# Relative-position attention: row blocks in the order of widths 4, 3, 1, 2 and two outgoing score buffers

### What is the reference?

```python
def _skew(QEr):
    B, H, R, C = QEr.shape
    padded = jnp.pad(QEr, ((0, 0), (0, 0), (0, 0), (1, 0)))
    return padded.reshape(B, H, C + 1, R)[:, :, 1:, :]

QEr = jnp.einsum('bhsd,ld->bhsl', q, Er_s)
Srel = _skew(QEr)
QK = jnp.einsum('bhsd,bhtd->bhst', q, k)
attn = (QK + Srel) / math.sqrt(dh)
attn = jnp.where(causal[None, None], attn, -jnp.inf)
attn = jax.nn.softmax(attn, axis=-1)
out = jnp.einsum('bhst,bhtd->bhsd', attn, v)
```

### What was edited?

The order of the four widths in each group becomes 4, 3, 1, 2. `rel_out` has two buffers in place of four; as steps of different width now share one, ACT waits for both halves of the store of two steps before, where it waited for its own half of four steps before. Through `ORDER` the sizes of the other rings follow: `rel_out` is 4 and 3 blocks wide per head (before 4, 1, 3, 2), and the four buffers of `scores` and `probsT` are 4, 4, 3, 3 wide (before 4, 4, 2, 2).

```diff
-    ORDER = (3, 0, 2, 1)
+    ORDER = (3, 2, 0, 1)
...
-    NO, NI = 4, 4
+    NO, NI = 2, 4
...
                     if later(b * STEPS + a - NO + 1):
-                        act.wait_ge(rel_stored[a % NO][half], (b * (STEPS // NO) + a // NO) * 16).then_inc(apart_act, 1)
+                        for h in range(half, 2):
+                            act.wait_ge(rel_stored[a % NO][h], (b * (STEPS // NO) + a // NO) * 16).then_inc(apart_act, 1)
```

### What does the profiler show before the change?

The page is one execution under the profiler, slowest core; times in us unless marked ns, Lnnn a source line. Parts: engine busy times, 40 slices in busy tenths (PEclk is TensorE's granted clock), DMA queues, the critical chain, the costliest instruction groups (busy, mean ns, idle before and its releaser), DMA issues. The chain is left out here.

```text
span 3678.1 us, 66973 instructions
## 1 busy us (share of the span) xinstructions
PE 3092.3 (84%) x17078; PEld 1569.9 (43%) x17185; DVE 2460.8 (67%) x7484; ACT 2174.6 (59%) x2906; POOL 1134.9 (31%) x1290
## 2 busy tenths in 40 slices
PE   5999998787688888759968888888379999974997
PEld 3344442333333333226635555555234444323665
DVE  4777776888677788652227777878867777766331
ACT  1777777665399899931116666676537777760111
POOL 4444441000566565211123333331242322111232
PEclk8999999999799999969988989998589999996998
DMA  5322430000533343110039989997041222112342
GB/s 153 91 74 71 97 77 13 24 1 5 155 99 99 94 124 104 33 54 0 0 88 317 303 280 295 305 319 264 3 108 42 51 67 48 36 36 97 87 103 57
DMA packets 212159, 392.90 MB, mean 107 GB/s; under 512 B 24633, under 2 KB 76985, under 8 KB 211657
## 3 DMA queue, kind: packets, MB, share of 16 engines
q1 hardware_dynamic: 168777, 296.38, 29.1%
q10 hardware_dynamic: 36864, 83.90, 6.1%
q0 software_dynamic: 6144, 8.39, 1.4%
HBM read 189.88 MB, written 96.47 MB: 78 GB/s over the span
## 5 line engine op out<-in xcount | busy, mean ns | idle before, releaser
L515 DVE CUSTOM_DVE_ANT_0 A_sums<-A_ring_ps,A_bias 128x512 bf16<-128x512 f32 x1536 | 1034.3, 686 | 397.2 <-PE A_ring_ps L322 366.4
L576 ACT ACTIVATE A_probs<-A_p_ps 128x1024 f32<-128x1024 f32 x768 | 779.3, 1016 | 237.9 <-PE A_p_ps L337 168.0
L322 PE MATMUL A_ring_ps<-A_k_stack,A_q_stack 96*128 96x512 bf16 x1536 | 574.5, 391 | 98.2 <-DVE A_maxima L515 28.5
L567 ACT ACTIVATE A_p_ps<-A_biasT 128x1024 f32<-128x1024 bf16 (+1 forms) x512 | 525.7, 1027 | 48.5 <-ACT A_probs L576 1.2
L337 PE MATMUL A_p_ps<-A_q_stack,A_k_stack 99*128 99x512 bf16 x1536 | 463.6, 383 | 33.4 <-ACT A_p_ps L567 27.8
L353 PE MATMUL A_oT_ps<-A_probs,A_v_aug 128*17 128x512 f32 x3072 | 409.8, 605 | 13.3 <-DVE A_o_tok L411 12.2
L322 PEld LDWEIGHTS A_ring_ps<-A_k_stack,A_q_stack 96*128 96x128 bf16 x1536 | 147.6, 97 | 604.7 <-DVE A_maxima L515 373.8
L1165 DVE CUSTOM_DVE_ANT_0 A_scores<-A_qk_ps,A_rel_in 128x384 f32<-128x384 f32 (+3 forms) x512 | 232.1, 485 | 83.0 <-PE A_qk_ps L1049 73.2
L1072 PE MATMUL A_t_ps<-ident,A_scores 128*128 128x128 f32 x1280 | 228.9, 301 | 58.3 <-DVE A_probsT L1155 49.4
L1220 ACT ACTIVATE A_rel_out<-A_rel_ps 128x1024 f32<-128x1024 f32 (+3 forms) x256 | 180.2, 704 | 146.7 <-PE A_rel_ps L1038 144.3
L1155 DVE COPY A_probsT<-A_t_ps 128x384 f32<-128x384 f32 (+3 forms) x512 | 228.9, 484 | 55.8 <-PE A_t_ps L1072 48.4
(11 more groups left out here) (345 smaller groups left out, 5277.1 us busy)
## 6 DMA issues: line engine op xcount, KB each, us to landing
A_k_stack<-A_parts SPq DMA_DIRECT2D x192, 256.0 KB, 5.0
A_q_stack<-A_parts SPq DMA_DIRECT2D x192, 256.0 KB, 5.5
A_rel_dram<-A_rel_out ACTq DMA_DIRECT2D x64, 512.0 KB, 5.2
A_rel_in<-A_rel_dram SPq DMA_DIRECT2D x64, 512.0 KB, 5.5
A_rel_dram<-A_rel_out ACTq DMA_DIRECT2D x64, 384.0 KB, 4.7
A_rel_in<-A_rel_dram SPq DMA_DIRECT2D x64, 384.0 KB
A_ctxT<-in_ctxT SPq DMA_DIRECT2D x32, 512.0 KB, 6.4
A_mask_in<-in_mask SPq DMA_DIRECT2D x64, 256.0 KB, 4.4
```

The source lines that it names most:

```text
L322: nc.tensor.matmul(bank(*turn)[:, :], q_stack[0:KS, a_par, j * GH + i, t * P:(t + 1) * P], k_stack[0:KS, a_par, j * GH + i, :], start=True ...
L515: nc.vector.tensor_tensor_reduce(out=sums[:, i % NX, :], in0=bank("p1", s * GH + i)[:, :], in1=bias[:, t, :], scale=-1.0, scalar=3.4028235 ...
L567: nc.scalar.activation(p2_ps[half][:, :, :], turned, ACT.Copy).then_inc(seeded, 1)
L576: nc.scalar.activation(probs[:, s % 2 * 2 + half, :, :], p2_ps[half][:, :, :], ACT.Exp).then_inc(exp_done, 1)
```

### How long did it take before?

| what | value |
|---|---|
| median of 3 runs | 3671.83 us (3661.88 to 3672.77) |
| profiled execution, its own time | 3679.84 us |
| its span in the profile | 3678.1 us |
| mean granted TensorE clock | 0.925 of full speed |
| PE busy | 3092.3 us (84%) |
| DVE busy | 2460.8 us (67%) |
| ACT busy | 2174.6 us (59%) |
| POOL busy | 1134.9 us (31%) |

### What happened to the run time?

Run time stayed within half a per cent, down by 0.35%.

| kernel | median us | ratio to before, 95% interval |
|---|---|---|
| before (8 runs) | 3666.75 (3659.83 to 3672.77) | |
| changed (8 runs) | 3658.14 (3647.74 to 3660.62) | 0.9965 [0.9951, 0.9978] |

The change gains 0.35%, 0.22% to 0.49%; of 3666.75 us that is 13 us by the ratio, and 8.6 us by the two medians. The profiled execution of the kernel before (3679.84 us) lies above all of its eight runs, so the two spans (3678.1 and 3658.8 us) differ by more than the kernels do; sizes are taken from the ratios, and the traces say where.

A forecast was written before the change was run, and what follows sets the result against it. PE, busy 89%, was taken as nearest to the limit, kept idle mostly by DVE. The order's 20 us gain less 4 us for the buffers gave -16 us, so 3656 us, range 3628 to 3694.

The forecast's parts named there:

- The gain of the order: PE's wait for DVE's copy that frees the transposes' PSUM, about 47 us: nearly half to come back, some 20 us.
- The step as forecast: DVE's copies plus score passes per step: 4.9 us against 2.8 us before, 3.9 us for every pair after.
- The price of the two buffers: ACT waiting for stores before reusing an outgoing buffer: only late ones felt, 4 us including the slower filling.
- the 6.4 us: Time ACT leaves a store before needing its buffer: 3 x 2.48 us less a copy of 1.03 us.
- The way to the other side: Stores and loads of widths 4 and 3 burst, ACT loses about 1 us per group: 3700 us; slower had chance 0.28.
- The DMA engines at 0.94: DMA share in the layer before, at 310 GB/s; a burst on engines already that busy was to delay landings.

### Why the prediction came out right, and what was wrong in it

The time was forecast as 3656 us, 16 us less than the 3671.83 us of the kernel before that were known then (the order to gain 20, the two buffers to cost 4). The kernel took 3658.14 us with a ratio of 0.9965 [0.9951, 0.9978], 13 us less by the ratio. The direction and the opposite signs of the two terms held. Both terms were too small (27 us or more where 20 were forecast, 14 us or more where 4 were), and what they missed nearly cancelled: that the total came so near is luck.

**The main cause.** At each step DVE copies the probabilities of the step two back and makes the scores of the present one. With the order 4, 1, 3, 2 these widths add up to 7 in one step and to 3 in the next; with 4, 3, 1, 2 always to 5. It is this pairing two steps apart that gains. With two buffers the order 4, 1, 3, 2 took 1.002 of the time before, 4, 3, 1, 2 took 0.9965, and 4, 2, 1, 3, also even, took 0.9964 (3656.81 us). With the old four buffers 4, 2, 3, 1, as uneven as before, stayed at 0.9998 [0.9988, 1.0008]. In the whole layer's trace before, DVE stood idle ahead of its wide copies and hardly ever ahead of the narrowest:

```profile
L1155 DVE COPY A_probsT<-A_t_ps 128x512 f32<-128x512 f32 x128 | 82.5, 683 | 28.1 <-PE A_t_ps L1072 28.0
...
L1155 DVE COPY A_probsT<-A_t_ps 128x384 f32<-128x384 f32 x128 | 65.2, 550 | 22.6 <-PE A_t_ps L1072 18.1 <-issue 4.1
...
L1155 DVE COPY A_probsT<-A_t_ps 128x128 f32<-128x128 f32 x128 | 31.8, 284 | 0.3
```

With the new order these waits are 2.8, 8.2 and 19.5 us:

```profile
L1155 DVE COPY A_probsT<-A_t_ps 128x512 f32<-128x512 f32 x128 | 82.7, 684 | 2.8 <-PE A_t_ps L1072 2.0
...
L1155 DVE COPY A_probsT<-A_t_ps 128x384 f32<-128x384 f32 x128 | 65.4, 551 | 8.2 <-PE A_t_ps L1072 7.2
...
L1155 DVE COPY A_probsT<-A_t_ps 128x128 f32<-128x128 f32 x128 | 32.9, 286 | 19.5 <-PE A_t_ps L1072 14.5 <-issue 5.0
```

That the pairing gains through DVE's work is the likeliest reading, but it was not shown apart from PE's. PE has nearly the same pairs: ahead of its relative scores of width 4 it made six transposes (two heads of width 3) with the old order, and makes two (two heads of width 1) with the new one. First before, then changed:

```profile
2330.41 0.87 PE L1072 MATMUL A_t_ps<-ident,A_scores 128*128 128x128 f32 x6
2331.12 0.60 PE L1038 MATMUL A_rel_ps<-A_er_stack,A_q_stack 96*128 96x512 bf16 x2
```

```profile
2102.85 0.44 PE L1072 MATMUL A_t_ps<-ident,A_scores 128*128 128x128 f32 x2
2103.13 0.60 PE L1038 MATMUL A_rel_ps<-A_er_stack,A_q_stack 96*128 96x512 bf16 x2
```

In the four orders that were run the two go together, so the runs cannot tell them apart.

**The gain of the order, forecast at 20 us.** It was read from PE's wait for DVE's copy, 47 us over the layer, half of which was to come back; nothing stood behind the half. What the order is worth depends on the buffers that it meets. When both kernels have two buffers it is 20 us. With a third buffer, which leaves part of the waits for stores in place, the new order took 0.9927 [0.9912, 0.9943] of the kernel before, so the order is worth 27 us (21 to 32) or more. With half of the bytes on the way through DRAM (the relative scores of every second head neither stored nor loaded), so that stores land early, the new order is at 0.988 (0.986 to 0.991) of the old, some 43 us; that is an estimate for a kernel whose stores never hold it up. The step as forecast was for such a kernel, and it measured 27 to 43 us in place of 20. And PE's wait for the copy was not all of it: it fell only from 49.4 to 42.1 us in the layer, and from 46.3 to 37.4 us with half of the bytes. DVE's wait for PE's transposes fell from 48.4 to 24.6 us, but its wait for PE's content scores rose:

```profile
DVE A_scores L1165 <- PE A_qk_ps L1049: 73.2, 46, 28.6
```

```profile
DVE A_scores L1165 <- PE A_qk_ps L1049: 90.0, 76, 30.0
```

A further part is in PE's busy time, next point.

**TensorE's clock, not in the forecast.** From 1950 to 2500 us the granted clock was 0.94 before and 0.97 after:

```profile
1950.00:2500.00 550.00, 480.71 (x4437) 308.74 (x4440) 426.64 (x1464) 370.90 (x705) 178.64 (x324) 0.94 0.93 303
```

```profile
1950.00:2500.00 550.00, 472.55 (x4562) 300.96 (x4562) 438.90 (x1510) 388.99 (x730) 181.29 (x330) 0.97 0.95 311
```

In slices of half a microsecond it stands at 1.0 or at 0.50, but for the slices in which it changes; these are the levels of 2.4 and 1.2 GHz. Summed over the 560 us from 1950 to 2510 us, the lower level held for 68 us before and 34 us after. With uneven steps it held for 48 to 68 us in four kernels, with even steps for 31 to 41 us in four, one trace of each. One fall of the clock in the kernel before, at 2336.5 us, follows a wait of 1.41 us for DVE's copy; the first and the last line are the same four projection matmuls ahead of it and behind it:

```profile
2327.09 1.96 PE L1009 MATMUL A_front_ps<-A_xnT,A_wq 128*128 128x512 f32 x4
...
2334.04 0.41 PE L1060 MATMUL A_oT_ps<-A_probsT,A_v_aug 128*17 128x128 f32 x8
2335.86 0.92 PE L1072 MATMUL A_t_ps<-ident,A_scores 128*128 128x128 f32 x4 [1.41 <-DVE A_probsT L1155]
...
2338.79 3.62 PE L1009 MATMUL A_front_ps<-A_xnT,A_wq 128*128 128x512 f32 x4
```

PE then ran at the lower level until 2343.5 us, and the projection that took 1.96 us before took 3.62 us. The same number of transposes (1280) was 228.9 us busy in the layer before and 211.5 after. The Trainium skill, "TensorE: Matmul & The Clock Gate", Part 1, gives two states for this clock gate, 1.2 and 2.4 GHz, and says that how busy PE has been recently sets it; by the two levels, the traces agree. If PE was busy through all of the 34 us that are now at 2.4 GHz instead of 1.2, they are worth half, 17 us. That is the upper end of an estimate: the traced execution of the kernel before took 13 us more than its median, and the kernel with the order 4, 2, 3, 1 and four buffers, whose time was the same as before, had 48 us at the lower level, from where the way to 34 is worth 7 us. How much of the order's gain runs through the clock and how much through the waits was not separated, as the same waits can bring both about.

**The price of the two buffers, forecast at 4 us.** It is the term that failed most. A store was held to have 6.4 us from issue to the next use of its buffer, against a landing of 4.9 us at the median, so that only late ones would be felt. ACT waited 71.1 us for stores, 42 times. What this costs the kernel: with a third buffer, that takes the waits ahead of widths 3 and 2 away, it took 3641.48 us, 0.9927 against 0.9965, so 14 us (6 to 22); from there to the 0.988 of the pair with half of the bytes it is another 0.47%, 17 us. So the price with the new order is 14 us at least, and by estimate up to some 30 us. The last part is an upper bound for the remaining wait, as halving the bytes also lightened POOL and the loads. In the old order the two buffers alone cost less, 1.002 [1.0009, 1.0031], 7 us: the price depends on the order that it comes with.

Two things made the 6.4 us wrong. It was made of mean positions, but the new order puts the two narrow steps side by side, and the copy of width 2 needs the buffer of width 3 across the shortest step. From 1950 to 2500 us ACT came to that buffer 4.9 us after its copy into it had ended (median of 27), and in 400 us that form alone waited 29.9 us of 45.7. And the store of width 3 now follows right on that of width 4, and lands later, before and after:

```profile
A_rel_dram<-A_rel_out ACTq DMA_DIRECT2D x64, 384.0 KB, 4.7
```

```profile
A_rel_dram<-A_rel_out ACTq DMA_DIRECT2D x64, 384.0 KB, 5.7
```

With all of the bytes it took 5.7 and 5.9 us in the two kernels in which it follows on width 4, and 4.1 to 5.4 us in the four in which it does not; one of these, the old order with two buffers, had 5.4, so its place behind width 4 is not the only thing that delays it. The Trainium skill, "DMA: Bandwidth & Descriptors", Anatomy of one DMA, gives about 2.0 us and bytes / 436e9 for one transfer alone on the GpSimd path, which by estimate is 2.9 us for 384 KB; these stores go from ACT's queue and share the engines with loads, and 4.7 and 5.7 us is what they took.

**The way to the other side.** Forecast as the danger was that the burst of widths 4 and 3 lengthens landings to 7 or 8 us, that ACT, with PE behind it, loses about 1 us in each of 32 groups, and that evening brings nothing: 3700 us. The landings did not lengthen so far (5.0 us at the median, 4.9 before). The loss came all the same: PE's wait for ACT's copy went from 13.1 to 43.0 us, 30 us more. That evening brings nothing did not come true.

**The DMA engines at 0.94** looked like a limit, and were none for the kernel before: with half of the bytes, at a share of 0.60, it took 0.999 [0.9976, 1.0004] of its time. In the changed kernel bytes do count, through the landing of its stores: with half of them it went from 0.9965 to 0.9874 of the time before, and ACT's wait for stores from 71.1 to 7.9 us.

### What carries over to other kernels?

In a software pipeline that works on several steps at once, add up for each engine the widths of the steps that meet on it, at their distance, and order them so that every sum is the same; with uneven sums two engines wait for each other in turn, and the gain of evening can be larger than what the wait of either one falls by. Before taking buffers of an outgoing ring away, measure the time from the issue of a store to the next use of its buffer at the shortest steps, with the landing time that the new order will give, and do not work it out from means. A high busy share of the DMA engines says little about their being the limit until half of the bytes have been tried.

### What did the runs show of the hardware?

- The granted clock of TensorE stood at 0.50 for 7 us at a stretch (2336.5 to 2343.5 us) after a wait of 1.41 us among narrow matmuls, and the four kernels with uneven steps spent 48 to 68 us of 560 at that level, the four with even steps 31 to 41 us.
- Stores of the first head of each pair alone (half of the bytes, rows half as long) landed in 2.5 us at the median where the full ones took 5.0, and the DMA share from 1950 to 2500 us went from 0.95 at 311 GB/s to 0.63 at 184 GB/s, both in the new order with two buffers.
